# TensorE's and SyncE's step programs written out in full, with the other engines' loops kept

## The chip, the cores and the metric

One core of one Trainium2 chip runs the kernel. The metric is device time in microseconds (us), from runs of the whole kernel. The engines are TensorE (PE, with its weight loads shown as PEld), VectorE (DVE), ScalarE (ACT), GpSimd (POOL) and SyncE (SP, which here issues all DMAs). Each engine has an instruction stream and a sequencer of its own; they meet only at semaphores. What a sequencer does by itself, such as a branch or a register operation, the trace lists under PEldq, DVEq, ACTq, POOLq and SPq.

## The reference, cut to what matters

```
x: 8 x 1024 x 512, ctx: 8 x 64 x 256, 16 heads of 32

x = x + tanh(g_xattn) * attention(layernorm(x), ctx, ctx)     # q, k, v and output projections with biases
x = x + tanh(g_ffn) * ffn(layernorm(x))                       # rounded to 8 bits, ternary 512 x 512 weights, bias
```

`attention` projects q from x and k, v from ctx, takes softmax(q k' / sqrt(32)) v per head, and projects the result with Wo.

## The kernel before, in words

The 8 x 1024 rows of x are cut into 16 groups of 512 rows (four tiles of 128). What is needed once (weights split into a high and a low half, keys and values) is made at the start. After that the work is a software pipeline of steps: in step s, group s goes through scores, softmax and the product with the values, group s - 1 through the output projection, the second layer norm and the feed-forward part, group s + 1 through the q projection, and groups s + 2 and s + 3 through loading and the first layer norm. Every engine has a `step(s, b, slot, bank)` function of its own (lines 297, 475, 677, 901 and 1127), which fixes the order of that engine's work by hand, and every wait is a semaphore count that follows from s.

All five engines run their steps through one helper:

```
with engine.Fori(0, (LOOP_END - LOOP_START) // 4) as it:          # L223
    for n in range(4):
        step(LOOP_START + n + 4 * it, ...)
for s in range(LOOP_END, LAST_STEP + 1):                          # L227
    step(s, s // 2, s % 2, s // 2 % 2)
```

LOOP_START is 1, LOOP_END 13 and LAST_STEP 14. So the body of the loop holds four steps, which run three times as steps 1 to 12, and steps 13 and 14 follow as straight code. The loop's counter `it` is a register; semaphore counts and addresses that depend on it are worked out by register instructions in each stream. At the end of the body stands an addition and a compare-and-branch. The branch is taken twice per engine, between steps 4 and 5 and between steps 8 and 9; the third time it falls through to step 13. Those two places are called the two loop edges here. SP and PE run step 0 and the work before it as straight code ahead of the loop.

Around an edge these instructions matter. At the end of a step DVE runs `add_ffn`, `divide` and `low_attT` for each tile (L882, L890 and L892, L898). `low_attT` writes attT_lo for a tile. PE's next step begins with `project_out` (twelve matmuls of L362 on attT and wo for each tile), and its first one waits for the first attT_lo of the step before. PE then takes turns between `score_for_max` (L394), `transpose_att` (L447) and the further `project_out`. DVE's next step begins with `add_attention` (L846), which waits for the first `project_out`, and goes on with `row_max` (L840), `low_attT` and the other `add_attention`. PE's third `score_for_max` waits for the first `row_max`, and its third `project_out` for the first `add_attention` and the third `low_attT`. SP ends a step by storing the finished group (L320) and begins the next with the load of x for three steps later (L300).

Of the kernel before, what the change touches and what calls it, by code (L numbers as in the profile page):

```python
# [62 lines left out]
LOOP_START, LOOP_END, LAST_STEP = 1, G - 3, G - 2  # L63
# [5 lines left out]
def has(g):  # L69

    return not isinstance(g, int) or 0 <= g < G


def build(nc, x, ctx_in, g_x, g_f, wq, bq, wk, bk, wv, bv, wo, bo, wt, bias, act_scale, out):
# [3 lines left out]
    with ExitStack() as ctx:  # L78
# [138 lines left out]
        def run_steps(engine, step):  # L217

            with engine.Fori(0, (LOOP_END - LOOP_START) // 4) as it:  # L223
                for n in range(4):
                    step(LOOP_START + n + 4 * it, (LOOP_START + n) // 2 + 2 * it, (LOOP_START + n) % 2,
                         (LOOP_START + n) // 2 % 2)
            for s in range(LOOP_END, LAST_STEP + 1):  # L227
                step(s, s // 2, s % 2, s // 2 % 2)
# [3 lines left out]
        def _(sp):  # L232
# [24 lines left out]
            def transpose_xn(g, slot):  # L257
                for n in range(2):
                    sp.wait_ge(xn_split, T * g + 2 * n + 2)
                    sp.sem_inc(split_seen, 1)  # L260
                    tiles = slice(2 * n, 2 * n + 2)
                    sp.dma_start(xnT[:, slot, tiles, :, :, :].rearrange("p t h c n -> p (t h c) n"),
                                 xn_hilo[:, tiles, :, :].rearrange("p t h d -> p (t h d)"),
                                 transpose=True).then_inc(xnT_ready, 16)

            def transpose_yq(g, n):
                sp.wait_ge(yq_ready, 2 * g + n + 1)
                sp.sem_inc(split_seen, 1)
                tiles = slice(2 * n, 2 * n + 2)
                sp.dma_start(yqT[:, tiles, :, :].rearrange("p t c n -> p (t c) n"),  # L270
                             yq[:, tiles, :].rearrange("p t d -> p (t d)"), transpose=True).then_inc(yqT_ready[n], 16)

            def place_queries(s, n):
                sp.wait_ge(qT_ready, C * (s + 1) + 2 * n + 2)
                if has(s):
                    sp.sem_inc(queries_seen, 1)
                    sp.wait_ge(scored, C * s + 2 * n + 2)
                for dst, row, src in ((q_hilo, 0, qT_hi), (q_hilo, 64, qT_lo), (q_max, 0, qT_hi)):
                    for j in range(2):
                        sp.dma_start(dst[row:row + 64, 4 * n + j:4 * n + j + 3:2, :],  # L280
                                     src[64 * j:64 * j + 64, 2 * n:2 * n + 2, :]).then_inc(q_placed, 16)

            def place_keys(b, bank):
                for dst, row, src in ((kb_hi[bank], 0, kT_hi), (kb_hi[bank], 64, kT_hi), (kb_lo[bank], 0, kT_lo)):
                    for j in range(HPC):
                        row_j = row + j % 2 * DK
                        sp.dma_start(dst[row_j:row_j + DK, j // 2:PAIRS:2, j % 2 * KEYS:(j % 2 + 1) * KEYS],
                                     src[j * DK:(j + 1) * DK, :, bass.ts(b, KEYS)]).then_inc(kb_ready, 16)

            def place_values(b, bank):  # L290
                for dst, row in ((vb_hi[bank], 0), (vb_lo[bank], KEYS)):
                    for h in range(2):
                        sp.dma_start(dst[h * KEYS:(h + 1) * KEYS, :, h * (DK + 1):h * (DK + 1) + DK],
                                     v_all[row:row + KEYS, bass.ts(b, 1), :]
                                     .rearrange("p o (a e d) -> p (o a) e d", e=2, d=DK)[:, :, h, :]).then_inc(vb_ready, 16)

            def step(s, b, slot, bank):
                if has(s + 3):
                    sp.wait_ge(xn_ready, T * (s + 2))
                    sp.dma_start(x_in[:, 1 - slot, :, :], x_g[s + 3]).then_inc(x_loaded[1 - slot], 16)  # L300
                if has(s):
                    sp.wait_ge(out_stored[slot], 16 * (b + 1))
                    sp.dma_start(res[:, slot, :, :], x_g[s]).then_inc(res_loaded[slot], 16)
                if slot == 0 and has(s + 2):
                    if has(s - 1):
                        sp.wait_ge(scored, C * s)
                    place_keys(b + 1, 1 - bank)
                if slot == 1 and has(s + 1):
                    sp.wait_ge(pv_done, T * s)
                    place_values(b + 1, 1 - bank)  # L310
                if has(s + 2):
                    transpose_xn(s + 2, slot)
                for n in range(2):
                    if has(s - 1):
                        transpose_yq(s - 1, n)
                    if has(s + 1):
                        place_queries(s, n)
                if has(s - 1):
                    sp.wait_ge(out_ready, T * s)
                    sp.dma_start(out_g[s - 1], res[:, 1 - slot, :, :]).then_inc(out_stored[1 - slot], 16)  # L320
# [13 lines left out]
            place_queries(-1, 1)  # L334
            sp.wait_ge(v_moved, 64)
            place_values(0, 0)
            step(0, 0, 0, 0)
            run_steps(sp, step)

            sp.wait_ge(out_stored[1], 16 * (B1 + 1))  # L340
            sp.dma_start(res[:, 1, :, :], x_g[G1]).then_inc(res_loaded[1], 16)
# [16 lines left out]
        def _(pe):  # L358
# [26 lines left out]
            def score_for_max(s, b, bank, t):  # L385
                if t >= 2:
                    pe.wait_ge(max_ready, T * s + t - 1)
                elif has(s - 1):
                    pe.wait_ge(att_ready, T * (s - 1) + t + 3)
                if t == 0:  # L390
                    pe.wait_ge(q_placed, Q_MOVES * (s + 1))
                    pe.wait_ge(kb_ready, K_MOVES * (b + 1))
                for p in range(PAIRS):
                    last = pe.matmul(ps_score[:, t % 2, p * P:(p + 1) * P], q_hilo[:, p, t * P:(t + 1) * P],  # L394
                                     kb_hi[bank][:, p, :], start=True, stop=True)
                last.then_inc(max_scored, 1)
# [53 lines left out]
            def project_out(g, s, t):  # L450
                if t >= 2:
                    pe.wait_ge(x1_ready, T * g + t - 1)

                pe.wait_ge(attT_ready, T * g + t + 1)
                ts = slice(t * P, (t + 1) * P)
                for k in range(C):
                    last = split_mm(ps_proj[:, t % 2, :],
                                    ((attT_hi[:, k, ts], wo_hi[:, k, :]), (attT_hi[:, k, ts], wo_lo[:, k, :]),
                                     (attT_lo[:, k, ts], wo_hi[:, k, :])), k == 0, k == C - 1)
                last.then_inc(wo_done, 1)  # L460
# [14 lines left out]
            def step(s, b, slot, bank):  # L475
                for t in range(T):
                    if has(s - 1):
                        project_out(s - 1, s, t)
                    if has(s):
                        if t == 0:  # L480
                            score_for_max(s, b, bank, 0)
                    if t == 0 and has(s - 1):
                        transpose_att(s - 1, 2)
                    if t < T - 1 and has(s):
                        score_for_max(s, b, bank, t + 1)
                    if t == 0 and has(s - 1):
                        transpose_att(s - 1, 3)
                if has(s + 1):
                    project_q(s + 1, s, 1 - slot, 0, range(0, C // 2))
                if has(s):  # L490
                    transpose_max(s)
                if has(s + 1):
                    project_q(s + 1, s, 1 - slot, 0, range(C // 2, C))
                for n in range(2):
                    score(s, bank, 2 * n)
                    score(s, bank, 2 * n + 1)
                    project_q(s + 1, s, 1 - slot, n + 1)
                project_q(s + 1, s, 1 - slot, C - 1)
                for t in range(T):
                    if has(s - 1):  # L500
                        feed_forward(s - 1, s, t)
                    if has(s):
                        apply_v(s, b, bank, t)
                    if has(s) and t >= 2:
                        transpose_att(s, t - 2)
# [66 lines left out]
                if t >= 2:  # L572
                    transpose_att(0, t - 2)
            pe.wait_ge(wo_ready, C)
            run_steps(pe, step)


            score_for_max(G1, B1, 1, 0)
# [657 lines left out]
```

## Time and profile before

| | us |
|---|---|
| median of 3 runs | 692.83 |
| lowest and highest run | 689.58 and 692.94 |
| the profiled execution's own time | 692.9 |
| its span, first to last instruction | 690.8 |

| engine | busy us | share of the span |
|---|---|---|
| PE | 594.4 | 86% |
| DVE | 505.6 | 73% |
| POOL | 429.1 | 62% |
| ACT | 400.2 | 58% |

The span is what the trace covers; the execution's own time is 2.1 us longer. Matmuls overlap and their ends are modelled, so PE's share is not the share of its peak. The mean granted TensorE clock was 0.957 of full speed. In the chain of work that ended last PE has 26%, POOL 23%, DVE 20% and ACT 9%, so the steps as a whole are bound by a chain through four engines.

### The profile page before, as it was taken

The page shows a single profiled execution, that of the slowest core. Times are in us where ns is not written, and L with a number is a line of the kernel's source. Part 1 is how long each engine was busy: PE and PEld are TensorE (multiplying, and loading weights), DVE is VectorE, ACT ScalarE, POOL GpSimd, SP SyncE. Part 2 cuts the span into 40 slices and gives each one's busy share as a digit, 9 for nine tenths or more (in the row PEclk, how much of TensorE's full clock was granted, in tenths as well). Part 3 has the DMA queues.
Part 4 walks back from the last instruction along what each step waited for, and adds up shares of the span by engine and source line. Part 5 has one row for each costly group of instructions (what it writes and reads, how often), then busy time and mean ns, then how long its engine had stood idle before and what let it go on. Part 6 is the DMA issues. An engine that isn't in the chain of part 4 may idle for free.

```text
span 690.8 us, 12936 instructions
## 1 busy us (share of the span) xinstructions
PE 594.4 (86%) x4459; PEld 316.8 (46%) x4488; DVE 505.6 (73%) x1083; ACT 400.2 (58%) x617; POOL 429.1 (62%) x346
## 2 busy tenths in 40 slices
PE   5474749999999989899999979999999999999494
PEld 2132335554545354555555444545555454645251
DVE  4742788787878767787878757888878786858464
ACT  3655526576675837575666637475656667372631
POOL 8743343948676664939485744939394857464564
PEclk9777979999999999999999989999999999999898
DMA  8578847568857674675955773766956765435004
GB/s 295 176 167 162 227 114 133 124 205 161 234 113 230 129 244 71 164 208 129 252 115 202 146 231 65 181 194 153 222 122 208 160 165 129 153 77 168 16 16 152
DMA packets 170735, 110.72 MB, mean 160 GB/s; under 512 B 135856, under 2 KB 161968, under 8 KB 164656
## 3 DMA queue, kind: packets, MB, share of 16 engines
q1 hardware_dynamic: 170672, 109.88, 62.0%
q8 instruction: 40, 0.66, 0.4%
q14 instruction: 23, 0.19, 0.1%
HBM read 39.07 MB, written 16.78 MB: 81 GB/s over the span
## 4 chain that ended last, share of the span: by engine, by line
PE 26%; POOL 23%; DVE 20%; issue 18%; ACT 9%; SPq 4%; POOLq 0%; DMA 0%; ACTq 0%; DVEq 0%
PE ps_proj L362 16%; POOL pT_lo L1114 7%; POOL res L1125 4%; DVE res L882 3%; POOL yq L1110 3%; PE ps_score L394 3%; ACT pT_hi L653 3%; DVE res L846 3%; POOL xn_hilo L1103 3%; PE ps_tr L447 2%; DVE nmax L840 2%; POOL res L1121 2%; POOL rstd L1094 2%; DVE q_max L862 2%; ACT p L651 2%
## 5 line engine op out<-in xcount | busy, mean ns | idle before, releaser
L362 PE MATMUL ps_proj<-xnT,wq_hi 128*128 128x512 f16 x512 | 156.8, 389 | 11.6 <-DMA xnT<-xn_hilo 11.6
L615 ACT ACTIVATE attT_hi<-ps_tr 128x512 f16<-128x512 f32 x64 | 38.0, 597 | 156.8 <-PE ps_tr L447 156.8
L1114 POOL TENSOR_TENSOR pT_lo<-p,pT_hi 128x1024 f16<-128x1024 f32 x48 | 101.6, 2131 | 39.2 <-ACT pT_hi L653 39.2
L1103 POOL TENSOR_TENSOR xn_hilo<-xn,xn_hilo 128x512 f16<-128x512 f32 x64 | 74.6, 1175 | 60.5 <-ACT xn_hilo L615 60.5
L362 PE MATMUL ps_proj<-wo_hi,attT_hi 128*128 128x512 f16 x256 | 98.7, 385 | 11.0 <-DVE attT_lo L898 11.0
L362 PE MATMUL ps_proj<-xnT,wq_lo 128*128 128x512 f16 x256 | 99.1, 387 | 0.0
L362 PE MATMUL ps_proj<-wo_hi,attT_lo 128*128 128x512 f16 x256 | 98.8, 386 | 0.0
L362 PE MATMUL ps_proj<-wo_lo,attT_hi 128*128 128x512 f16 x256 | 98.7, 385 | 0.0
L1099 POOL TENSOR_TENSOR rstd<-ve,half 128x2 f32<-128x2 f32 x32 | 22.5, 703 | 121.1 <-DVE ve L857 121.1
L840 DVE TENSOR_REDUCE nmax<-ps_score 128x16 bf16<-128x1024 f32 x64 | 77.7, 1217 | 15.2 <-PE ps_score L394 15.2
L1125 POOL TENSOR_TENSOR res<-res,bias_b 128x512 f32<-128x512 f32 x64 | 79.5, 1274 | 11.1 <-DVE pT_lo L823 11.1
L362 PEld LDWEIGHTS ps_proj<-xnT,wq_hi 128*128 128x128 f16 x512 | 49.5, 100 | 72.1 <-issue 16.9
L1121 POOL TENSOR_TENSOR res<-res,bo_b 128x512 f32<-128x512 f32 x64 | 80.8, 1300 | 0.0
L835 DVE SCALAR_TENSOR_TENSOR qT_lo<-ps_proj,bq,qT_hi 128x512 f16<-128x512 f32 x64 | 47.8, 747 | 44.5 <-ACT qT_hi L634 44.4
L471 PE MATMUL ps_proj<-wt_T,yqT 128*128 128x512 bf16 x227 | 60.5, 388 | 19.3 <-DVE qT_lo L835 12.0
L846 DVE SCALAR_TENSOR_TENSOR res<-ps_proj,consts,res 128x512 f32<-128x512 f32 x64 | 47.9, 749 | 36.8 <-PE ps_proj L362 36.5
L433 PE MATMUL ps_score<-vb_hi,pT_hi 128*128 128x66 f16 x512 | 56.3, 198 | 21.0 <-DVE pT_lo L823 20.8
L658 ACT ACTIVATE y<-res,nmean 128x512 f32<-128x512 f32 x64 | 46.1, 720 | 40.7 <-DVE nmean L852 40.4
L651 ACT ACTIVATE p<-ps_score 128x1024 f32<-128x1024 f32 x64 | 66.6, 1041 | 4.3 <-PE ps_score L417 3.4
L669 ACT ACTIVATE ps_tr<-res,nb,a 128x512 f32<-128x512 f32 x64 | 50.9, 798 | 28.5 <-DVE nb L871 27.2
L653 ACT ACTIVATE pT_hi<-ps_score 128x1024 f16<-128x1024 f32 x64 | 67.0, 1047 | 0.0
L433 PEld LDWEIGHTS ps_score<-vb_hi,pT_hi 128*128 128x128 f16 x512 | 49.2, 100 | 33.6 <-issue 28.6
(94 smaller groups left out, 1250.7 us busy)
## 6 DMA issues: line engine op xcount, KB each, us to landing
x_in<-in_x SPq DMA_DIRECT2D x16, 1024.0 KB, 6.6
res<-in_x SPq DMA_DIRECT2D x16, 1024.0 KB, 5.9
out_x<-res SPq DMA_DIRECT2D x15, 1024.0 KB, 4.7
q_hilo<-qT_hi SPq DMA_DIRECT2D x64, 128.0 KB, 2.4
q_hilo<-qT_lo SPq DMA_DIRECT2D x64, 128.0 KB, 2.4
q_max<-qT_hi SPq DMA_DIRECT2D x64, 128.0 KB, 2.4
y<-in_L_xattn_Wq SPq DMA_DIRECT2D x1, 1024.0 KB, 10.8
pT_hi<-in_L_ffn_ternary_weight SPq DMA_DIRECT2D x1, 1024.0 KB, 16.0
```

What stands on the lines that cost most here:

```text
L362: last = pe.matmul(dst, lhsT, rhs, start=k0 and n == 0, stop=k1 and n == len(pairs) - 1)
L433: pe.matmul(dst, pT_hi[:, p, ts], vb_hi[bank][:, p, :], start=True, stop=False)
L471: last = pe.matmul(ps_proj[:, t % 2, :], yqT[:, t, k, :], wt_T[:, k, :], start=k == 0, stop=k == C - 1)
L651: nc.scalar.activation(p32[:, c % 2, :], ps_score[:, c % 2, :], ACT.Exp, scale=SM_SCALE, bias=PSCALE_LN).then_inc(p32_ready, 1)
L653: nc.scalar.activation(pT_hi[:, 2 * c:2 * c + 2, :].rearrange("p a n -> p (a n)"), ps_score[:, c % 2, :], ACT.Exp, scale=SM_SCALE, bias=PS ...
L669: nc.scalar.activation(ps_tr[:, 1 - t % 2, :], res[:, slot, t, :], ACT.Identity, scale=a2[:, t:t + 1], bias=nb2[:, t:t + 1]).then_inc(y_re ...
L840: V.tensor_reduce(nmax[:, t, :], ps_score[:, t % 2, :].rearrange("p (h k) -> p h k", k=KEYS), AX_X, ALU.max, negate=True).then_inc(max_rea ...
L846: V.scalar_tensor_tensor(out=res[:, slot, t, :], in0=ps_proj[:, t % 2, :], scalar=consts[:, 0:1], in1=res[:, slot, t, :], op0=ALU.mult, op ...
L1103: gp.tensor_tensor(xn_hilo[:, t, 1, :], xn[:, t % 2, :], xn_hilo[:, t, 0, :], ALU.subtract).then_inc(xn_split, 1)
L1114: gp.tensor_tensor(pT_lo[:, 2 * c:2 * c + 2, :].rearrange("p a n -> p (a n)"), p32[:, c % 2, :], pT_hi[:, 2 * c:2 * c + 2, :].rearrange("p ...
L1121: gp.tensor_tensor(res[:, slot, t, :], res[:, slot, t, :], bo_b[:, :], ALU.add).then_inc(res_biased, 1)
L1125: gp.tensor_tensor(res[:, slot, t, :], res[:, slot, t, :], bias_b[:, :], ALU.add).then_inc(x1_biased, 1)
```

## The change

PE's and SP's streams are written out for all steps: SP from step 0 to 14, PE from step 1 to 14, with plain numbers in place of the loop's register. DVE, ACT and POOL keep `run_steps` and its loop. No operation on data is added, removed or put elsewhere.

```
--- before.py
+++ after.py
@@ -334,8 +334,8 @@
             place_queries(-1, 1)
             sp.wait_ge(v_moved, 64)
             place_values(0, 0)
-            step(0, 0, 0, 0)
-            run_steps(sp, step)
+            for s in range(LAST_STEP + 1):
+                step(s, s // 2, s % 2, s // 2 % 2)
 
             sp.wait_ge(out_stored[1], 16 * (B1 + 1))
             sp.dma_start(res[:, 1, :, :], x_g[G1]).then_inc(res_loaded[1], 16)
@@ -572,7 +572,8 @@
                 if t >= 2:
                     transpose_att(0, t - 2)
             pe.wait_ge(wo_ready, C)
-            run_steps(pe, step)
+            for s in range(LOOP_START, LAST_STEP + 1):
+                step(s, s // 2, s % 2, s // 2 % 2)
 
 
             score_for_max(G1, B1, 1, 0)
```

On PE, the end of the loop's body (the end of steps 4, 8 and 12) and the start of step 13 in the stream before; ps_tr is the transposed attention of a tile, ps_proj the output projection:

```order
L434 MATMUL ps_score<-vb_lo,pT_hi 128x66
L435 MATMUL ps_score<-vb_hi,pT_lo 128x66
L447 MATMUL ps_tr<-ident,att 128x128 [waits att_ready,y_rounded,maxT_ready]
L447 MATMUL ps_tr<-ident,att 128x128 x3
L223 REGISTER_ALU
L223 COMPARE_AND_BRANCH
L362 MATMUL ps_proj<-wo_hi,attT_hi 128x512 [waits attT_ready]
L362 MATMUL ps_proj<-wo_lo,attT_hi 128x512
```

The same place in the changed stream, at the end of step 4:

```order
L434 MATMUL ps_score<-vb_lo,pT_hi 128x66
L435 MATMUL ps_score<-vb_hi,pT_lo 128x66
L447 MATMUL ps_tr<-ident,att 128x128 [waits att_ready,y_rounded,maxT_ready]
L447 MATMUL ps_tr<-ident,att 128x128 x3
L362 MATMUL ps_proj<-wo_hi,attT_hi 128x512 [waits attT_ready]
L362 MATMUL ps_proj<-wo_lo,attT_hi 128x512
```

The addition and the branch are gone, and the projection's matmuls follow the transposes directly; the semaphores that they wait for are the same.

On SP, the end of the loop's body in the stream before, at the store of a finished group:

```order
L280 DMA q_hilo<-qT_lo 64x2x512 x2
L280 DMA q_max<-qT_hi 64x2x512 x2
L320 DMA out_x<-res 128x2048 [waits out_ready]
L223 REGISTER_ALU
L223 COMPARE_AND_BRANCH
```

And the changed stream there, at the end of one step and the start of the next:

```order
L280 DMA q_hilo<-qT_lo 64x2x512 x2
L280 DMA q_max<-qT_hi 64x2x512 x2
L320 DMA out_x<-res 128x2048 [waits out_ready]
L300 DMA x_in<-in_x 128x2048 [waits xn_ready]
L303 DMA res<-in_x 128x2048 [waits out_stored1]
L293 DMA vb_hi<-v_all 64x8x32 [waits pv_done]
```

The store is followed at once by the next step's load, with no branch and, in the steps of the loop, no register instructions between them.

## Rows read from the trace of the kernel before

**Rows 1.** The page: span; the instruction queue q8 (packets, MB, share of 16 engines).

```profile
span 690.8 us, 12936 instructions
...
q8 instruction: 40, 0.66, 0.4%
```

**Rows 2.** Stretches from first to next first `project_out`: us, engines' busy us (instructions), PEclk, DMA, GB/s.

```profile
101.65:138.43 36.78, 35.01 (x275) 18.85 (x277) 29.26 (x66) 23.96 (x38) 22.50 (x18) 1.00 0.66 143
...
212.01:251.44 39.43, 35.00 (x274) 18.88 (x277) 31.91 (x70) 26.55 (x42) 27.89 (x24) 1.00 0.66 180
251.44:290.50 39.06, 36.68 (x275) 19.56 (x277) 28.13 (x63) 20.91 (x32) 22.58 (x18) 0.96 0.62 153
...
364.05:403.45 39.40, 35.00 (x274) 18.88 (x277) 31.91 (x70) 26.53 (x42) 27.87 (x24) 0.99 0.66 179
403.45:444.27 40.82, 37.95 (x274) 19.75 (x277) 27.97 (x63) 21.36 (x34) 22.41 (x18) 0.93 0.60 147
...
517.83:554.51 36.68, 35.01 (x275) 18.89 (x277) 29.85 (x67) 23.82 (x38) 25.16 (x21) 1.00 0.67 178
```

**Rows 3.** Line 223, whole run: sequencer, count, ns min/median/max, first and last start (us).

```profile
L223 PEldq COMPARE_BRANCH  x3: 83/3838/3902, 247.4 to 553.2; - x3
```

**Rows 4.** Line 223 around the first edge, 240 to 260 us: PE's and SP's sequencers.

```profile
L223 PEldq COMPARE_BRANCH  x1: 3902/3902/3902, 247.4 to 247.4; - x1
...
L223 SPq COMPARE_BRANCH  x1: 63/63/63, 249.8 to 249.8; - x1
L223 SPq FUSED_REGOPS  x1: 69/69/69, 250.2 to 250.2; - x1
```

**Rows 5.** Line 223, DVE's sequencer, around the first edge and (last two) the second.

```profile
L223 DVEq COMPARE_BRANCH  x1: 63/63/63, 249.6 to 249.6; - x1
...
L223 DVEq FUSED_REGOPS  x1: 74/74/74, 254.3 to 254.3; - x1
...
L223 DVEq COMPARE_BRANCH  x1: 72/72/72, 401.6 to 401.6; - x1
...
L223 DVEq FUSED_REGOPS  x1: 74/74/74, 406.0 to 406.0; - x1
```

**Rows 6.** PE's timeline: ordinary step (first row), both edges: start, us, [idle before <-releaser].

```profile
212.01 0.39 PE L362 MATMUL ps_proj<-wo_hi,attT_hi 128*128 128x512 f16 x1 [0.53 <-DVE attT_lo L898]
...
251.44 0.39 PE L362 MATMUL ps_proj<-wo_hi,attT_hi 128*128 128x512 f16 x1 [3.14 <-DVE attT_lo L898]
...
256.41 0.33 PE L394 MATMUL ps_score<-kb_hi,q_hilo 128*128 128x128 f16 x3 [0.24 <-issue]
...
403.45 0.60 PE L362 MATMUL ps_proj<-wo_hi,attT_hi 128*128 128x512 f16 x1 [3.10 <-DVE attT_lo L898]
...
410.39 0.33 PE L394 MATMUL ps_score<-kb_hi,q_hilo 128*128 128x128 f16 x3 [1.11 <-issue]
```

**Rows 7.** DVE's timeline in the ordinary step that starts at 212 us.

```profile
211.27 0.68 DVE L898 TENSOR_TENSOR attT_lo<-ps_tr,attT_hi 128x512 f16<-128x512 f32 x1
...
214.88 0.75 DVE L846 SCALAR_TENSOR_TENSOR res<-ps_proj,consts,res 128x512 f32<-128x512 f32 x1 [0.78 <-PE ps_proj L362]
...
222.28 0.75 DVE L846 SCALAR_TENSOR_TENSOR res<-ps_proj,consts,res 128x512 f32<-128x512 f32 x1 [0.96 <-PE ps_proj L362]
```

**Rows 8.** DVE's timeline at both edges: attT_lo of the step's first tile, and `add_attention` after it.

```profile
247.96 0.68 DVE L898 TENSOR_TENSOR attT_lo<-ps_tr,attT_hi 128x512 f16<-128x512 f32 x1
...
255.91 0.75 DVE L846 SCALAR_TENSOR_TENSOR res<-ps_proj,consts,res 128x512 f32<-128x512 f32 x1 [5.12 <-PE ps_proj L362]
...
400.00 0.68 DVE L898 TENSOR_TENSOR attT_lo<-ps_tr,attT_hi 128x512 f16<-128x512 f32 x1
```

**Rows 9.** DMA queues, 249.6 to 254.4 us: packets, MB, share of 16 engines.

```profile
q1 hardware_dynamic: 201, 1.52, 88.9%
...
q14 instruction: 1, 0.01, 0.4%
```

**Rows 10.** Waits of SP's queue, whole run: us in total, times, longest us.

```profile
SPq L268 <- POOL yq L1110: 107.3, 16, 17.5
```

More of the change, by code:

```diff
@@ L336, in _ @@
             place_values(0, 0)
-            step(0, 0, 0, 0)
-            run_steps(sp, step)
+            for s in range(LAST_STEP + 1):
+                step(s, s // 2, s % 2, s // 2 % 2)
             sp.wait_ge(out_stored[1], 16 * (B1 + 1))
@@ L574, in _ @@
             pe.wait_ge(wo_ready, C)
-            run_steps(pe, step)
+            for s in range(LOOP_START, LAST_STEP + 1):
+                step(s, s // 2, s % 2, s // 2 % 2)
             score_for_max(G1, B1, 1, 0)
```

## The prediction

> **What bounds the kernel now.** The change can only act where PE or SP does something that a written-out program doesn't do, so I first cut the span into steps and look for uneven ones. The execution took 692.9 us, 2.1 us more than its span [rows 1], and 0.1 us more than the median of the runs, 692.83; I forecast against 692.9.
>
> The table of stretches, each from one first `project_out` to the next, shows an even rhythm with four exceptions [rows 2]. Step 1 takes 36.78 us and step 12 36.68 us, both inside the loop and with no branch taken at the step's end or just before its start. Steps 4 and 8, which end at a taken branch, take 39.43 and 39.40 us; steps 5 and 9, which follow it, take 39.06 and 40.82 us. In the body's order steps 4, 8 and 12 are the same code, and so are 1, 5 and 9. The surplus of the first edge is 39.43 + 39.06 - (36.68 + 36.78) = 5.03 us, that of the second 39.40 + 40.82 - 73.46 = 6.76 us: **11.8 us** in all.
>
> The rows of the loop's own line tell whose branch that is. PE's compare-and-branch has a minimum of 83 ns (the fall-through) and otherwise 3838 and 3902 ns [rows 3]. SP's takes 63 ns, and SP's next register instruction starts 0.4 us after the branch did [rows 4]. DVE's also takes 63 and 72 ns, but its next instruction of any kind starts at 254.3 after a branch at 249.6, and at 406.0 after 401.6: 4.7 and 4.4 us with no instruction started by the sequencer, where the stream goes on straight [rows 5]. So two engines stop at an edge, PE and DVE, and only one of them is relieved.
>
> PE's stop is the one that shows. In an ordinary step PE starts its first projection at 212.01, 0.06 us after attT_lo is done (211.27 + 0.68) [rows 6, 7]. At the edges attT_lo is done at 248.64 and 400.68 [rows 8], and PE starts at 251.44 and 403.45 [rows 6]: 2.80 and 2.77 us later, thus 2.74 and 2.71 us late. After the stop PE's busy time is 36.68 and 37.95 us instead of 35.01, with the granted clock at 0.96 and 0.93, part of the step being at 1.2 GHz [rows 2]; that is 1.67 and 2.94 us more. Then a pause of 0.24 and 1.11 us follows in the middle of eight matmuls that wait for nothing the profile knows [rows 6]. These add up to 4.65 and 6.76 us beside surpluses of 5.03 and 6.76 us. The surplus is PE's branch and its aftermath.
>
> **The change, part by part.** *PE's two taken branches go:* at most 11.8 us, if nothing else is late. I take all of it out and then put back what is late next.
>
> *DVE's loop stays, and is late next.* Today its stop is covered: at the first edge DVE can go on at 254.3 + 0.07 = 254.4, but `add_attention` waits until 255.91 for PE [rows 5, 8]. Without PE's stop the same instruction is wanted 3.61 us after attT_lo began (214.88 - 211.27) [rows 7], at 247.96 + 3.61 = 251.57 and at 400.00 + 3.61 = 403.61 [rows 8]. DVE is ready at 254.4 and 406.1, so it is 2.8 and 2.5 us late. It has slack: its third `add_attention` waits 0.96 us for PE in an ordinary step [rows 7], and up to there DVE runs without a pause. PE, which needs DVE's first `row_max` only for its third `score_for_max`, has a second projection and two transposes to run before that, so I count DVE's own delay. So 1.8 and 1.5 us stay on the path, **3.3 us** together. From below this is nothing, if DVE's code comes sooner; from above it is the whole lateness, 5.3 us, if the 0.96 us don't help.
>
> *DVE's stop itself* may change length. A packet of the instruction queue q14 moves between 249.6 and 254.4, while data fills 88.9% of the DMA engines [rows 9]. The changed SP issues the next load of x right behind the store, some 0.4 us sooner, so the same packet meets the same store and possibly more of the load. The near end is PE's shorter stop, 3.8 us [rows 3], which would take 0.9 and 0.6 us off the 3.3; the far end, which no row shows, I set at twice the two stops, 9.1 us more on the path and the whole gain gone. I take 4.7 and 4.4 us as they are, the same engine at the same place.
>
> *PE's clock:* PE now waits for DVE's first `row_max` and later for the scores' input. These waits stay below DVE's lateness of 2.8 us, and are shorter than the idle 3.14 and 3.10 us that came before the falls [rows 6]; after 0.53 us the clock stood at 1.00 [rows 2, 6]. I take no fall, and as the other bound both measured ones, 1.67 + 2.94 = 4.6 us.
>
> *Register instructions on PE and SP* go with the loop. PE starts 0.06 us after what it waits for, so there is at most 0.06 us in each of 12 steps, 0.7 us; I take 0, since PE waits for DVE there anyway. SP's branch costs 0.4 us at an edge, hidden by its 107.3 us of waiting for yq alone [rows 10]; without that cover the two edges would give 0.8 us. Writing out the first four steps of SP costs nothing for the same reason.
>
> The sum: 692.9 - 11.8 + 3.3 = 684.4, I say **684.5 us**.
>
> The Trainium skill speaks against this in one place: "Advanced Engine Details and Errata", section Control Flow Timing, gives a compare-and-branch about 108 ns. By that the two branches would give back 0.2 us and the time would be 692.7. The trace agrees only for the fall-through (83 ns) and for the record of DVE's branch, and differs for PE's taken ones (3838 and 3902 ns).
>
> **The rivals.**
>
> *DVE's stop costs nothing* (681.1 us, 692.9 - 11.8). For it: the idle time of DVE before `add_attention` is put down to PE [rows 8], and DVE's code may come sooner once PE fetches none at the same moment. Against it: the start at 254.3, with nothing to wait for. By the Trainium skill, "Runtime: NRT & Kernel Launch", section Instruction fetch mechanics, this would be the case: most engines hold two blocks of 256 instructions and only a target outside them must be fetched, and DVE's loop has fewer than 512. DVE's 4.7 us and the packet in it speak against that.
>
> *PE loses its clock while it waits for DVE* or DVE's code comes a good microsecond later than now (689.0 us, 684.4 + 4.6). For it: both past stops were followed by a fall. Against it: the waits would be spread in two or three shorter ones.
>
> *The branch's time is only a wait with another name*, and PE would stand there anyway (692.7 us, two fall-throughs of 0.08 us less than now). For it: the idle time is put down to attT_lo. Against it: attT_lo is done 2.8 us before PE starts.
>
> *Slower: the straight program can't be brought up in time.* PE's program is now read in one piece, and each new block of it might hold PE up as the block behind each edge did, by 0.24 to 1.11 us [rows 6]. Of the 40 packets of q8 [rows 1] some 30 would lie in steps 1 to 14, which fill three quarters of the span. At 0.24 us each this eats 7 us of the 8.5, at 1.11 us the time is 684.4 + 33 = 717 us; it decides from 8.5 / 30 = 0.28 us per block. Against it: the loop's body too is four steps of straight code, and in steps 1, 4, 8 and 12 PE's busy time is the same 35.0 us within a step length equal to 0.1 us or explained by the edge.
>
> **How the numbers follow.** The forecast, with part of DVE's lateness left, 0.66: it covers 682 to 687. DVE's stop without cost 0.10. The lost clock 0.12, of which three quarters stay below 689.4. No effect 0.08. Slower 0.04. About 0.5%, or 3.5 us, is what a measurement of this kernel can tell from no change, so faster means under 689.4: 0.66 + 0.10 + 0.09 = 0.85; the same 0.11; slower 0.04. The range from 680.8 to 689.2 takes in the full gain and the lost clock, and leaves out no effect and slower, with some of the clock's case.
>
> **What would show it.** In the profile after, no PE branch at line 223; steps 4 and 8 at about 36.7 us; steps 5 and 9 at about 38.6 us, with DVE starting 4.4 to 4.7 us after its branch and `add_attention` starting with that and not with PE; PEclk 1.00 there. If steps 5 and 9 come down to 36.8 us, DVE was not late. If they stay at 39 us or more, with PEclk below 1, the clock was lost. If all steps grow alike, the straight program is the cause, and the forecast is wrong altogether.

## The result

The changed kernel takes 685.64 us (median of 5 runs, 685.49 to 686.8); the kernel before, run beside it, 692.94 us. The ratio is 0.9892, with a 95% interval from 0.9862 to 0.9923: faster by 1.1%. The forecast was 684.5 us. The profiled execution after has a span of 683.5 us, 7.3 us less than before.

The page after begins with the span, and of its DMA section the two instruction queues are shown: packets, MB, share of 16 engines [rows 1].

```profile
span 683.5 us, 12610 instructions
...
q8 instruction: 36, 0.59, 0.4%
q14 instruction: 24, 0.20, 0.1%
```

326 fewer instructions run, all of them the sequencers' own, since the engines' counts are the same as before. The queue q8 has 36 packets in place of 40; it has 40 in every run here in which PE keeps its loop and 36 in every other, so it is read as PE's code.

The stretches from one first `project_out` to the next, with the columns of [rows 2], for steps 1, 4, 5, 8, 9 and 12:

```profile
100.93:137.67 36.74, 34.98 (x275) 18.86 (x277) 29.15 (x66) 23.96 (x38) 22.46 (x18) 1.00 0.61 139
...
211.23:247.90 36.67, 34.99 (x275) 18.89 (x277) 29.84 (x67) 23.72 (x38) 25.15 (x21) 1.00 0.68 179
247.90:287.90 40.00, 35.15 (x274) 18.94 (x277) 30.40 (x67) 23.88 (x37) 25.87 (x22) 1.00 0.68 162
...
361.42:398.09 36.67, 34.99 (x274) 18.88 (x277) 29.84 (x67) 23.93 (x38) 25.15 (x21) 1.00 0.67 178
398.09:437.28 39.19, 35.33 (x275) 18.83 (x277) 29.79 (x67) 24.07 (x38) 25.15 (x21) 1.00 0.67 165
...
510.81:547.49 36.68, 34.99 (x274) 18.84 (x277) 29.84 (x67) 23.95 (x38) 25.15 (x21) 1.00 0.68 178
```

Steps 4 and 8 have lost their surplus altogether, 39.43 and 39.40 us against 36.67 now, and the clock stands at 1.00 in all of them. Steps 5 and 9 have not: 40.00 and 39.19 us. Over the four steps there were 11.79 us of surplus, and 40.00 + 39.19 - 2 x 36.74 = 5.71 us are left. The 6.1 us that have gone are most of the 7.3; another 0.7 us lies ahead of step 1, which begins at 100.93 in place of 101.65, where PE's stream is the same in both kernels. In the twelve traces of this document step 1 begins anywhere from 100.93 to 103.08 us, so these 0.7 us are not to be read as a gain.

What is left is VectorE's. Line 223 in the changed kernel, DVE's sequencer at the two edges, as in [rows 5]:

```profile
L223 DVEq COMPARE_BRANCH  x1: 63/63/63, 248.8 to 248.8; - x1
L223 DVEq FUSED_REGOPS  x1: 74/74/74, 254.1 to 254.1; - x1
...
L223 DVEq COMPARE_BRANCH  x1: 72/72/72, 399.0 to 399.0; - x1
L223 DVEq FUSED_REGOPS  x1: 74/74/74, 404.2 to 404.2; - x1
```

The stop, from branch to next instruction, is 5.3 and 5.2 us; it was 4.7 and 4.4. DVE's timeline after: attT_lo of the first tile and the first `add_attention` at each edge, as in [rows 8], and at the first edge the third `add_attention`:

```profile
247.16 0.68 DVE L899 TENSOR_TENSOR attT_lo<-ps_tr,attT_hi 128x512 f16<-128x512 f32 x1
...
254.30 0.75 DVE L847 SCALAR_TENSOR_TENSOR res<-ps_proj,consts,res 128x512 f32<-128x512 f32 x1 [4.32 <-issue]
...
260.71 0.74 DVE L847 SCALAR_TENSOR_TENSOR res<-ps_proj,consts,res 128x512 f32<-128x512 f32 x1
...
397.36 0.68 DVE L899 TENSOR_TENSOR attT_lo<-ps_tr,attT_hi 128x512 f16<-128x512 f32 x1
...
404.42 0.75 DVE L847 SCALAR_TENSOR_TENSOR res<-ps_proj,consts,res 128x512 f32<-128x512 f32 x1 [4.24 <-issue]
```

Lines behind PE's edit are one higher than before. Before, the idle time in front of `add_attention` ended with PE [rows 8]; now it is "issue", time in which DVE waited for nothing the profile shows. An ordinary step has `add_attention` 3.61 us after attT_lo begins [rows 7], so DVE is 254.30 - 250.77 = 3.53 and 404.42 - 400.97 = 3.45 us late. Its slack of 0.96 us is used up as forecast: the third `add_attention` has no idle time before it. PE now waits instead, as PE's waits in step 5 show (us in total, times, longest); the second of them, for yqT, is taken up with e6:

```profile
PE ps_score L394 <- DVE nmax L841: 1.5, 1, 1.5
PE ps_proj L471 <- DMA yqT<-yq: 1.4, 1, 1.4
```

Why the stop is longer can be suspected from SP's queue. Its timeline at the first edge, before and then after, shows the store of the finished group and the next load of x:

```profile
249.33 0.38 SPq L320 DMA_DIRECT2D out_x<-res  x1
250.45 0.34 SPq L300 DMA_DIRECT2D x_in<-in_x  x1
```

```profile
248.53 0.36 SPq L320 DMA_DIRECT2D out_x<-res  x1
248.93 0.43 SPq L300 DMA_DIRECT2D x_in<-in_x  x1
```

The load follows the store after 0.40 us in place of 1.12: 0.7 us sooner, where the prediction said some 0.4.

### The profile page after: what moved, and what is told of

It reads as the page before. It is cut to its first block, busy times and chain, and to the rows that moved or that the text cites. A ratio compares the mean times of both kernels' runs of the same rounds, so it can differ in the third digit from the quotient of the medians.

```text
span 683.5 us, 12610 instructions
## 1 busy us (share of the span) xinstructions
PE 589.9 (86%) x4459; PEld 315.2 (46%) x4488; DVE 505.1 (74%) x1083; ACT 399.9 (59%) x617; POOL 428.9 (63%) x346
## 4 chain that ended last, share of the span: by engine, by line
POOL 23%; DVE 22%; PE 21%; issue 19%; ACT 9%; SPq 4%; POOLq 0%; DMA 0%; DVEq 0%; ACTq 0%
PE ps_proj L362 14%; POOL pT_lo L1115 7%; POOL res L1126 4%; DVE res L883 4%; POOL yq L1111 3%; DVE res L847 3%; ACT pT_hi L654 3%; POOL xn_hilo L1104 3%; DVE nmax L841 2%; PE ps_score L394 2%; POOL res L1122 2%; DVE attT_lo L899 2%; POOL rstd L1095 2%; PE ps_tr L447 2%; DVE q_max L863 2%
## 5 line engine op out<-in xcount | busy, mean ns | idle before, releaser
L1115 POOL TENSOR_TENSOR pT_lo<-p,pT_hi 128x1024 f16<-128x1024 f32 x48 | 101.5, 2129 | 38.7 <-ACT pT_hi L654 38.6
L362 PE MATMUL ps_proj<-wo_hi,attT_hi 128*128 128x512 f16 x256 | 97.2, 380 | 4.8 <-DVE attT_lo L899 4.7
L362 PE MATMUL ps_proj<-wo_hi,attT_lo 128*128 128x512 f16 x256 | 97.0, 379 | 0.0
L362 PE MATMUL ps_proj<-wo_lo,attT_hi 128*128 128x512 f16 x256 | 97.0, 379 | 0.0
```

What stands on the lines that cost most here:

```text
L362: last = pe.matmul(dst, lhsT, rhs, start=k0 and n == 0, stop=k1 and n == len(pairs) - 1)
L1115: gp.tensor_tensor(pT_lo[:, 2 * c:2 * c + 2, :].rearrange("p a n -> p (a n)"), p32[:, c % 2, :], pT_hi[:, 2 * c:2 * c + 2, :].rearrange("p ...
```

## The experiments

Theory A: at a taken branch PE and DVE stop because code has to be brought in by a transfer; PE's stop covered DVE's; DVE's stop now shows, and depends on what else moves. The table gives every run. A step is measured from first `project_out` to first `project_out`; the stop is DVE's, from branch to next instruction, at the two edges. Steps and stops are those of one profiled execution of each kernel (in e5 and e6 its fastest run). e1 to e4 ran on one chip, e5, e6, e7 and e9 on another, e8 and e10 on a third, so rows are compared by their ratio to the kernel before.

| kernel | median us | ratio, 95% interval | steps 4, 5, 8, 9 us | DVE's stop us |
|---|---|---|---|---|
| before | 692.94 | 1 | 39.43, 39.06, 39.40, 40.82 | 4.7, 4.4 |
| after: PE, SP written out | 685.64 | 0.9892, 0.9862 to 0.9923 | 36.67, 40.00, 36.67, 39.19 | 5.3, 5.2 |
| e1: PE alone | 685.71 | 0.9911, 0.9889 to 0.9933 | 36.68, 39.04, 36.68, 38.31 | 4.4, 4.3 |
| e2: SP alone | 696.30 | 1.0049, 1.0028 to 1.0069 | 39.25, 43.36, 39.32, 40.49 | 5.3, 5.3 |
| e3: PE, SP, DVE | 680.05 | 0.9834, 0.9811 to 0.9857 | 36.69, 36.76, 36.68, 36.76 | none |
| e4: after, DVE's loop of two steps | 681.14 | 0.9841, 0.9817 to 0.9864 | 36.68, 36.76, 36.67, 36.76 | 0.3 |
| e5: DVE alone | 693.62 | 1.0026, 0.9998 to 1.0053 | 39.34, 38.86, 38.98, 39.11 | none |
| e6: after, two loads of x later | 684.83 | 0.9904, 0.9873 to 0.9935 | 36.67, 38.62, 36.67, 38.66 | 4.6, 4.7 |
| e7: PE, DVE | 680.99 | 0.9844, 0.9818 to 0.9869 | 36.68, 36.76, 36.68, 36.75 | none |
| e8: all five | 679.93 | 0.9818, 0.9783 to 0.9853 | 36.60, 36.61, 36.60, 36.61 | none |
| e9: after, two stores later | 682.06 | 0.9852, 0.9816 to 0.9888 | 36.68, 37.17, 36.67, 36.78 | 3.0, 2.8 |
| e10: SP alone, two loads later | 689.27 | 0.9957, 0.9937 to 0.9977 | 39.19, 38.30, 39.45, 38.43 | 4.7, 4.6 |

**Whose stream is it? (e1, e2)** One half of the change each.

```
# e1: TensorE's edit alone             # e2: SyncE's edit alone
-run_steps(pe, step)                   -step(0, 0, 0, 0)
+for s in range(LOOP_START,            -run_steps(sp, step)
+               LAST_STEP + 1):        +for s in range(LAST_STEP + 1):
+    step(s, ...)                      +    step(s, ...)
```

> Only TensorE's stream is written out; SyncE keeps the loop. Theory A (TensorE's two taken branches were the cost; VectorE's stop at the same places is what is left, and SyncE's earlier load made that stop longer): steps 1 to 4 as in the changed kernel, VectorE's stop back from 5.2-5.3 us to 4.4-4.7 us, steps 5 and 9 at about 39.2 and 38.4 us in place of 40.00 and 39.19, time 683.5 to 685 us. Rival B (SyncE's written-out stream carries a good part of the gain): above 688 us.

> Only SyncE's stream is written out; TensorE keeps the loop. Theory A: TensorE's branches still take 3.8 to 3.9 us and cover VectorE's longer stop, so steps 4, 5, 8 and 9 stay at 39.4, 39, 39.4 and 40 to 41 us and the time at 692 to 694 us. Rival B: below 690 us.

With PE alone steps 4 and 8 lose their surplus as in the changed kernel, DVE's stop is back at 4.4 and 4.3 us, and steps 5 and 9 take 39.04 and 38.31 us, near the 39.2 and 38.4 expected. In e1's table of stretches:

```profile
249.01:288.05 39.04, 35.16 (x274) 18.93 (x277) 30.39 (x67) 23.67 (x37) 25.85 (x22) 1.00 0.69 166
398.28:436.59 38.31, 35.33 (x275) 18.81 (x277) 29.81 (x67) 24.10 (x38) 25.18 (x21) 1.00 0.66 169
```

In its profile these steps are 1.84 us shorter than with SP written out as well; the median, 685.71 us, is 0.7 us above the 685 expected at most, and the two ratios' intervals overlap, so the times alone don't tell e1 from the changed kernel. B falls: the gain is PE's.

SP alone makes the kernel slower, by 0.3 to 0.7%, which neither theory had. PE's timeline at e2's first edge shows where, in the middle of the eight matmuls of [rows 6] that paused for 0.24 us before:

```profile
254.30 0.44 PE L394 MATMUL ps_score<-kb_hi,q_hilo 128*128 128x128 f16 x5
258.87 0.48 PE L394 MATMUL ps_score<-kb_hi,q_hilo 128*128 128x128 f16 x3 [4.13 <-issue]
...
261.71 0.63 PE L362 MATMUL ps_proj<-wo_hi,attT_hi 128*128 128x512 f16 x1
```

PE pauses for 4.13 us, and the matmuls after it run at 1.2 GHz (0.63 us against 0.38, with a granted clock of 0.50 from 258.87 to 263.40 us): step 5 takes 43.36 us, 4.3 more than before. At the second edge nothing is lost: the pause is 0.79 us, before it was 1.11, and step 9 takes 40.49 us.

**Is the rest VectorE's loop, and its size? (e3, e4)**

```
# e3, beside the change                # e4, beside the change
-run_steps(dve, step)                  -run_steps(dve, step)
+for s in range(LOOP_START,            +with dve.Fori(0, (LOOP_END - LOOP_START) // 2) as it:
+               LAST_STEP + 1):        +    for n in range(2):
+    step(s, ...)                      +        step(LOOP_START + n + 2 * it, ...)
                                       +... (steps 13 and 14 as before)
```

> TensorE, SyncE and VectorE are written out. Theory A: what steps 5 and 9 of the changed kernel have over step 1 (3.26 and 2.45 us) is VectorE's stop and goes, 685.6 - 5.7 = 679.9 us, all steps 36.7 to 36.9 us. Rival C (the surplus comes from something else at these places, such as the other engines' loops or the transfers): 684 us or more.

> TensorE and SyncE written out, VectorE's loop has two steps in its body and runs six times: five taken branches in place of two, half the body. Theory A1 (a stop comes only where the body is too large to be held, as VectorE's of four steps is and ScalarE's isn't): no stop at any of the five, 680 us as if written out. Rival A2 (every taken branch of VectorE stops it for 4 to 5 us, whatever the body): five stops of which 2.5 to 3.3 us each stay on the path, 680 + 14 = 694 us.

Written out, DVE leaves no surplus: 680.05 us for 679.9 expected. Rival C falls. With a body half as long DVE takes five branches in place of two, and none stops it: at each of the five the next instruction starts 0.3 us after the branch. DVE's sequencer in e4 at the place of the first edge (the loop's line is 1036 there), and the stretches of steps 5 and 9:

```profile
L1036 DVEq COMPARE_BRANCH  x1: 67/67/67, 250.1 to 250.1; - x1
L1036 DVEq FUSED_REGOPS  x1: 74/74/74, 250.4 to 250.4; - x1
```

```profile
249.25:286.01 36.76, 34.99 (x274) 18.87 (x277) 29.90 (x67) 24.08 (x38) 25.16 (x21) 1.00 0.70 176
396.04:432.80 36.76, 34.99 (x274) 18.88 (x277) 29.89 (x67) 24.08 (x38) 25.15 (x21) 1.00 0.68 176
```

And the page of e4 for q14, which brought 24 packets in the changed kernel:

```profile
q14 instruction: 13, 0.11, 0.1%
```

So A2 falls: a taken branch costs DVE 0.3 us with the short body, and the stop goes together with the packets that q14 no longer has to bring. The Trainium skill, "Runtime: NRT & Kernel Launch", section Instruction fetch mechanics, states that a taken branch to a target outside the blocks at hand forces a transfer; the runs agree. It also gives most engines room for 512 instructions. To stay below that was not enough here: by a count of the trace's records DVE's body of four steps has 343 and is brought in anew, while ScalarE's of 223 and DVE's of two steps go on within 0.3 us. Where between 223 and 343 the limit lies no run shows.

**Does VectorE's stop count beside TensorE's? (e5)** The loop of DVE alone is written out, as in e3, with PE and SP as before.

> Only VectorE is written out; TensorE and SyncE keep the loop. Theory A (TensorE's longer stop covers VectorE's): no change that can be told, 691 to 693.5 us, TensorE's taken branches 3.8 to 3.9 us as before. Rival (VectorE's stop was on the path as well, beside TensorE's): 688 us or less.

No change that can be told: the ratio's interval holds 1. The profiled execution, 689.12 us, is the fastest of ten that reach up to 696.1, so its steps, 2.4 us shorter in sum than before, are not a gain either. PE's taken branches took 3.81 and 3.46 us, the second less than the 3.8 to 3.9 expected. PE's stop doesn't cover DVE's by being the longer one, as the expectation has it: in the kernel before it is 3.9 and 3.8 us against 4.7 and 4.4. It covers it because `add_attention` also waits for PE's first `project_out`, and at the first edge that came 1.5 us after DVE could go on (255.91 against 254.4) [rows 5, 8]. DVE's stop is worth 5.7 us of step time once PE's has gone (the changed kernel against e3), and nothing that can be told before that.

**What makes the stop longer? (e6, e9)**

```
# e6, in SyncE's step, for s in (5, 9) # e9, in SyncE's step, ahead of the store
 load of res                           sp.wait_ge(out_ready, T * s)
+load of x (moved from ahead of it)    +if s in (4, 8):
                                       +    sp.wait_ge(x1_ready, T * s + 1)
```

> The changed kernel with one edit: in steps 5 and 9 SyncE issues the load of x behind the load of the residual, so it comes some 5 us later and not right behind the store. Theory A (the early load lengthens VectorE's stop): the stop falls from 5.2-5.3 us to at most 4.4 us, steps 5 and 9 from 40.0 and 39.2 to 39.0 and 38.3 us, time 684 us. Rival D (the stop is longer for another reason, such as the code's place in memory): stop and steps stay.

> The changed kernel with one wait added: at the end of steps 4 and 8 SyncE holds the store of the finished group (and the loads behind it) until VectorE has done its first add_attention of the next step, so no large transfer runs while VectorE's code is brought in. Theory A (VectorE's stop is a transfer's fixed time plus waiting behind the store and the load): the stop falls to 3.0 to 3.5 us, steps 5 and 9 to 37.0 to 37.6 us unless the late loads cost something, time 680.5 to 682 us. Rival E (the stop doesn't depend on other transfers): it stays at 4.3 us or more and the steps get longer by what the late loads cost.

With the load moved away the stop is 4.6 and 4.7 us, not the 4.4 at most that was expected, and steps 5 and 9 fall to 38.62 and 38.66 us. The lateness is then 254.31 - 247.84 - 3.61 = 2.86 us, and less the slack of 0.96 this is 1.90, for a surplus of 38.62 - 36.74 = 1.88. The time doesn't show it: e6's ratio is no lower than the changed kernel's, so the load's part is read from stops and steps alone. The stops agree, at both edges: 5.2 or 5.3 us where the load follows the store at once (the changed kernel, e2), 4.3 to 4.7 where it comes later (before, e1, e6, e10). With the store away as well the stop is 3.0 and 2.8 us, and the surplus all but gone; the time, 682.06 us, is at the upper end of what was expected, and every run of e9 is below every run of e6. DVE in e6 and then in e9, first edge:

```profile
247.84 0.68 DVE L903 TENSOR_TENSOR attT_lo<-ps_tr,attT_hi 128x512 f16<-128x512 f32 x1
...
254.31 0.75 DVE L851 SCALAR_TENSOR_TENSOR res<-ps_proj,consts,res 128x512 f32<-128x512 f32 x1 [3.65 <-issue]
```

```profile
248.58 0.68 DVE L901 TENSOR_TENSOR attT_lo<-ps_tr,attT_hi 128x512 f16<-128x512 f32 x1
...
253.39 0.75 DVE L849 SCALAR_TENSOR_TENSOR res<-ps_proj,consts,res 128x512 f32<-128x512 f32 x1 [1.98 <-issue]
```

The DMA queues of e9 between 249.6 and 252.9 us, which takes in DVE's stop (250.2 to 253.2) but for its end, hold nothing but code, where [rows 9] had 201 packets of data:

```profile
q8 instruction: 1, 0.02, 1.8%
q14 instruction: 1, 0.01, 1.0%
```

In the changed kernel DVE's stop at the first edge has one packet of q14 as well, between 252.0 and 252.5 us:

```profile
q14 instruction: 1, 0.01, 3.9%
```

The packet's start shows what the data do. In e9 it starts at 251.24 us, 1.0 us after DVE's branch; in the kernel before at 252.46, 2.9 us after; in the changed kernel at 252.27, 3.5 us after. In all three DVE goes on 1.8 to 2.0 us after the packet's start. So the part that changes is the packet's wait for its turn. Rivals D and E fall: some 2.9 us of the stop are there with no data in the queues, the store adds 1.6 to 1.9 and the load right behind it 0.5 to 0.7. In e6 PE's wait of 1.4 us for yqT in step 5 has gone as well, and with it the 0.7 us by which that step was longer than DVE's lateness explains (40.00 - 36.74 = 3.26, against 3.53 - 0.96 = 2.57). SP's earlier load is not what made yqT late: in e1, with SP in its loop, PE has the same wait of 1.4 us in step 5, and the same 0.7 us (39.04 - 36.74 = 2.30, against a lateness of 254.45 - 248.27 - 3.61 = 2.57 less 0.96); the kernel before has 0.9 us of it there. Why it comes at the first edge alone, and not in e6, was not taken further.

**SP's load and PE's code (e10).** e2 with e6's edit: SP alone written out, two loads of x later.

> Only SyncE is written out, TensorE keeps the loop, and in steps 5 and 9 the load of x comes behind the load of the residual. Theory A (with SyncE alone written out, the early load of x held up TensorE's second block of code for 4.1 us and made the kernel 0.5% slower): that pause falls to 1.2 us or less, step 5 from 43.4 to 40 us or less, time back to 690 to 693 us. Rival G (SyncE's written-out code itself competes with TensorE's): the pause and 695 us or more stay.

PE's waits in step 5 (line 394 is 398 in this kernel) and the stretches of steps 5 and 9:

```profile
PE ps_score L398 <- issue: 1.4, 1, 1.4
```

```profile
250.78:289.08 38.30, 35.44 (x277) 18.93 (x277) 27.95 (x63) 21.86 (x35) 22.61 (x19) 1.00 0.69 157
402.05:440.48 38.43, 36.97 (x276) 19.27 (x276) 27.84 (x63) 21.32 (x33) 22.33 (x18) 0.96 0.61 154
```

The pause falls from 4.13 to 1.4 us, a little more than the 1.2 expected, and the time goes further down than expected, to 689.27 us: 0.4% faster than before, with PE's loop still there. G falls. The load of x, not SP's code, was what held up PE's. The packets of q8 bear it out: the one that ends the pause starts at 256.34 us in e2, at 254.06 in the kernel before and at 252.51 in e10, and PE goes on 2.4 to 2.7 us after it (258.87, 256.41, 255.21). Counted from PE's first `project_out` of the step it starts after 4.64, 2.62 and 1.73 us. So of the 3.9 us by which the pause grew from before to e2, 2.0 are the packet's; most of the rest is that PE came to this place sooner, with 3.04 us of busy time for the 17 matmuls before it in place of 4.73 at the lower clock.

**Is anything left? (e7, e8)** e7 is e3 without SP's edit; e8 writes out ScalarE and GpSimd too.

> TensorE and VectorE are written out, SyncE keeps its loop. Theory A (SyncE's part gives nothing): the same 680 us as with all three written out, SyncE's branch 0.3 to 0.4 us. Rival B (SyncE's part helps once nothing else stops): 681.5 us or more.

> All five engines are written out, no loop is left. Theory A (only TensorE and VectorE stopped; ScalarE's and GpSimd's bodies were held and their branches cost nothing on the path): the same as with TensorE, SyncE and VectorE written out, 679.5 to 681 us, all steps 36.7 to 36.9 us. Rival F (the two kept loops still cost something, by branches or register instructions): 678 us or less.

e7's steps are e3's to 0.02 us: SP's part gives nothing where it gives no harm. In e8 every one of the steps 1 to 12 takes 36.58 to 36.61 us, in place of 36.67 to 36.88; its time, 679.93 us, is within the intervals of e3 and e7, as theory A had it, though the steps say that the two kept loops cost some 0.1 us each step. Rival F, 678 us or less, falls. The ratios of e3 and e8 lie clear of the changed kernel's; those of e4 and e7 touch the end of its interval (0.9864 and 0.9869 against 0.9862), but neither has a surplus in any step. The times don't tell these four apart; e4 does it with a short loop.

## Why the prediction was right

*PE's branches were the surplus:* right. Of the 11.8 us that were to go before DVE's share is put back, 36.67 us in steps 4 and 8 and no fall of the clock are what was forecast, and e3, where DVE is out of the way, has no surplus left at all.

*DVE is late next:* right as a mechanism, with its place, its wait and its slack of 0.96 us. The size is the term that failed. Forecast were 3.3 us on the path, 1.8 and 1.5; measured are 3.26 and 2.45, together 5.7, more than the 5.3 that were its upper bound with the stops as they were. The step that failed is "I take 4.7 and 4.4 us as they are, the same engine at the same place". The sentence before it named the reason why they would not stay, SP's earlier load behind the store. The stop came to 5.3 and 5.2 us, and e1 (SP in its loop) has 4.4 and 4.3, e6 (load later) 4.6 and 4.7. In e1 the steps forecast as 38.6 and 38.3 are 39.04 and 38.31 us. The first edge had 0.7 us more from yqT, which was not foreseen, though the kernel before had 0.9 us of this wait too.

*The sum* came nearer than its terms. With 5.7 in place of 3.3 it gives 692.9 - 11.8 + 5.7 = 686.8 us, and 685.64 was measured. The 1.1 us between them are the 0.7 ahead of step 1 and some 0.4 spread over the rest, which no term foresaw; that they made up for half of the 2.4 us missed is luck.

*The clock:* right. PE's waits in steps 5 and 9 are 1.5 us and less, and PEclk is 1.00 in both.

*Register instructions:* taken as nothing. PE's and SP's left the ordinary steps at 36.67 to 36.88 us, as they were. e8 suggests that those of ScalarE and GpSimd are not quite nothing, about 0.1 us a step.

*SP's writing out costs nothing:* wrong in kind, if small here. The argument held for the branch but not for what SP's earlier issue collides with: 0.5% slower by itself (e2).

*The rivals:* "DVE's stop costs nothing" fell in the profile after, and with it the reading that a loop of fewer than 512 instructions needs no transfer (the Trainium skill, "Runtime: NRT & Kernel Launch", section Instruction fetch mechanics). That the branch's time was only a wait with another name fell with steps 4 and 8 at 36.67 us. The price of "about 108 ns" for a branch (the Trainium skill, "Advanced Engine Details and Errata", section Control Flow Timing) is of the right order only where no code has to come: 0.04 to 0.08 us in the records, with 0.3 to 0.4 us to the next instruction. PE's taken branches show 3.4 to 3.9 us. The slower case did not come: outside steps 5 and 9 the steps of PE's straight program take 36.66 to 36.88 us, as the ordinary ones did.

## What to carry to other kernels

Look at the loop's own line in the trace, per sequencer: the time from a branch to the next instruction shows which engines must bring in their body again. One stop can hide another, and not by being longer (PE's 3.9 us hid DVE's 4.7), so price the next one before the first is removed. Halving a loop's body can do as much as writing it out (DVE: two steps, five branches, no stop). Code comes by DMA beside the data, and its packet waits when the queues are full, so a large store or load issued just ahead of a branch lengthens the stop, and making the issuing engine quicker can make it worse.

## What was not expected of the hardware

A stop of DVE for code is 2.8 to 3.0 us with no data in the DMA queues, 4.3 to 4.7 with a store of 1 MB in them, and 5.2 to 5.3 with a load of 1 MB 0.4 us behind the store. After its code's packet has started, DVE takes 1.8 to 2.0 us to go on, full queues or not. PE's second pause for code, in the step behind the branch, went from 0.24 to 4.13 us, about half of it by the same load, and was 1.4 us when the load came later. DVE's kept loop of four steps also goes with 36.88 us for its third step, against 36.67 with DVE written out or in a loop of two; what that 0.2 us is was not tried.
